# Expert sums added straight into the output rows, pads aimed at a spare row, in a graph-layer plus mixture-of-experts kernel

## The chip, the cores and the metric

The kernel runs on one core of one Trainium2 chip. The metric is the device time of one launch in microseconds (us), the median over several runs.

## What is computed

There are N = 1250 tokens of D = 1024 values. A sparse graph layer comes first, then a feed-forward layer with 8 experts of which each token uses 2. Cut to what matters:

```python
W = zeros((1024, 1024)).at[src, dst].add(edge_weight)          # 21250 edges
x = x + (layernorm(x) @ W.T + bias)
h = layernorm(x)
logits = h @ router_w.T                                        # (1250, 8)
top, experts = top_k(logits, 2); gate = softmax(top)
y[e] = gelu(h @ w1[e].T + b1[e]) @ w2[e].T + b2[e]             # 512 hidden values
x = x + sum over the token's two experts of gate * y[expert]
```

## The kernel before

**First half.** The tokens go in ten tiles of 128 rows (the last one overlaps its neighbour by 30 rows, which are masked out of the routing). Per tile, TensorE multiplies by the graph matrix, VectorE adds the residual and writes `x1`, and SyncE's queue stores `x1` in a tensor `acc` in device memory. The tile is normalized, stored in a tensor `rows`, and routed: `pick` marks each token's two experts over 8 columns, `mk` is the sum of the two marks, and `rank_slots` works out a place for each of the two choices in a table `lists`. A GpSimd scatter writes there an entry of four words: the token's number twice (word 0 for gathering, word 1 for adding) and the gate. Entries that no token fills are pads: word 0 is 0, word 1 is N plus a number below 128, the gate is 0.

**Between the halves.** After the last tile VectorE builds the table `ftab`, which tells for every chunk its expert and first entry, and then, per output tile, how many chunks must be added before the tile is complete (`needf`, `needed`, from a column `before` kept while ranking).

**Second half.** Each expert's entries are worked off in chunks of C = 336 rows, in SP = 3 parts of 128, 128 and 80 rows. With these inputs there are eight chunks, one per expert. In a chunk `i`:

- GpSimd gathers the chunk's rows two chunks ahead (`gather`), and TensorE transposes them one chunk ahead (`turn_rows`);
- TensorE does `layer1` (four groups of 24 matmuls) and `layer2` for each part (24 matmuls);
- ScalarE does gelu, VectorE splits values in a high and a low half (`split_h`, `low_rows`, `low_units`; the latter prepares the next expert's weights);
- VectorE adds the bias (`sum_y`, into `xln`), ScalarE multiplies by the gate (`gated`, into `yout`, whose places are called `xb` and `xln` in the rows);
- GpSimd adds the part to the token rows of `acc` by an indirect DMA with an add (`add_rows`, three a chunk, 24 in all), whose landing raises the semaphore `y_added[p]`.

The row numbers for these adds stand in `dest_i`. Before each chunk's adds GpSimd fills it (`take_dest`): it waits until all adds of the chunk before have landed, copies word 1, and moves the pads of parts 1 and 2 by 128 and 256, so that every pad of a chunk has a row of its own among the SP * 128 rows that `acc` has beyond N.

**End.** SyncE's queue, once it has loaded all weights, waits for `needed_done` and then goes over the ten output tiles: it loads three numbers from `needed`, waits for that many adds of each part, and copies 128 rows of `acc` to `out` by a DMA from device memory to device memory (lines 424 and 427). It then waits for all ten copies.

The order on each engine is that of the code; engines meet only through semaphores. TensorE's `turn_rows(0, p)` puts the first chunk's three transposes in `psT`, `psA` and `psW`.

Of the kernel before, what the change touches and what calls it, by code (L numbers as in the profile page):

```python
# [21 lines left out]
ALU = mybir.AluOpType  # L22
ACT = mybir.ActivationFunctionType
AX = mybir.AxisListType
# [11 lines left out]
E = 8  # L36
# [74 lines left out]
def build_program(nc, x, src, dst, edge_w, bias, router, w1u, w2u, b1, b2, c16, c32, ci, cl, out):  # L111
    ctx = ExitStack()
    with ctx:  # L113
# [10 lines left out]
        acc = nc.dram_tensor("acc", [N + SP * P, D], F32).ap()  # L124
# [82 lines left out]
        mk = sb("mk", [P, 2, E], F16)  # L207
# [10 lines left out]
        before = sb("before", [1, TILES + 1], F32)  # L218
        needf = sb("needf", [1, SP, TILES], F32)
        needed = sb("needed", [1, SP * TILES], I32)  # L220
# [3 lines left out]
        pad_shift = sb("pad_shift", [P, SP], I32)  # L224
# [19 lines left out]
        for name in """k32_in consts_in edges_in biases_in ffn_bias_in pads_set codes_set quant_done edges_turned  # L244
                       wtab_done range_turned range_done range_row hot_done hotl_done hoth_done
                       code1h_done code1h_used bank_done codeW_done plow_done tsum_done whigh_done wlow_done dve_passed pool_passed act_passed sp_passed
                       xln_done hi1_done lo1_done t1_done aggr_done
                       gnn_done x1_done stats_done xln2_done hi2_done lo2_done t2_done
                       router_done
                       nb_done exp_done gate_done mask_done rank_done slot_done count_done table_done needed_done  # L250
# [3 lines left out]
                       y_done dest_done out_done  # L254
                       xsT_copied c_edge c_rng c_st c_ln c_rt c_rk c_tab""".split():
            s[name] = sem(name)
# [63 lines left out]
        def _(sp):  # L320
# [53 lines left out]
            for t in range(TILES + 1):  # L374
# [8 lines left out]
                if u >= 0:  # L383
                    sp.wait_ge(S["x1_done"], u + 1)
                    sp.dma_start(acc[tile_start(u):tile_start(u) + P, :], x1[:, u % 2, :]).then_inc(x1_out[u % 2], 16)
# [46 lines left out]
        def _(pool):  # L432
# [100 lines left out]
            def take_dest(i):  # L533


                if not (isinstance(i, int) and i == 0):
                    for p in range(SP):
                        pool.wait_ge(y_added[p], 16 * i)
                    pool.sem_inc(S["pool_passed"], 1)
                pool.tensor_copy(dest_i[:], entry_column(i, 1)).then_inc(S["dest_done"], 1)  # L540
                pool.wait_ge(S["dest_done"], (SP + 1) * i + 1)
                pool.sem_inc(S["pool_passed"], 1)

                for p in range(1, SP):
                    pool.tensor_scalar(pad_shift[:, p:p + 1], dest_i[:, p:p + 1], float(N), float(P * p), ALU.is_ge, ALU.mult
                                       ).then_inc(S["dest_done"], 1)
                pool.wait_ge(S["dest_done"], (SP + 1) * i + SP)
                pool.sem_inc(S["pool_passed"], 1)
                pool.tensor_tensor(dest_i[:, 1:SP], dest_i[:, 1:SP], pad_shift[:, 1:SP], ALU.add).then_inc(S["dest_done"], 1)
                pool.wait_ge(S["dest_done"], (SP + 1) * i + SP + 1)  # L550
                pool.sem_inc(S["pool_passed"], 1)
# [21 lines left out]
            add_chunk(last, False)  # L573

# [211 lines left out]
        def _(dve):  # L786
# [5 lines left out]
            c_rk = Chain(dve, S["c_rk"], 5)  # L792
# [251 lines left out]
            def rank_slots(t, h):  # L1044
# [5 lines left out]
                c_rk.inc(dve.tensor_copy(before[0:1, t:t + 1], psK[0:1, E - 1:E]))  # L1050
# [15 lines left out]
            def route(t, h):  # L1066
# [15 lines left out]
                K(dve.tensor_tensor(mk[:, 0, :], pick[:, 0, :], pick[:, 1, :], ALU.add))  # L1082
                dve.tensor_tensor(mcum[:, 1 - h, :], mcum[:, h, :], mk[:, 0, :], ALU.add).then_inc(S["mask_done"], 1)
# [65 lines left out]
            c_tab.inc(dve.tensor_scalar(before[:, TILES:TILES + 1], counts[:, E - 1:E], 1.0, None, ALU.max))  # L1149
# [18 lines left out]
            for p, (first, _) in enumerate(PARTS):  # L1168
                T_(dve.tensor_scalar(needf[:, p, :], before[:, 1:TILES + 1], float(first), None, ALU.is_gt))
                for n in range(1, CHUNKS_OF_ONE):  # L1170
                    T_(dve.scalar_tensor_tensor(needf[:, p, :], before[:, 1:TILES + 1], float(C * n + first), needf[:, p, :],
                                                ALU.is_gt, ALU.add))
            dve.tensor_scalar(needed[:], needf[:].rearrange("p s t -> p (s t)"), cnts[:, 4, E - 2:E - 1], None, ALU.add
                              ).then_inc(S["needed_done"], 1)
# [26 lines left out]

            def low_units(e, first_chunk, units):
# [10 lines left out]
            def chunk(i, e, first_chunk, final):  # L1213
# [9 lines left out]
                low_units(e, first_chunk, range(5, 6))  # L1223
                sum_y(i, e, 0)
# [17 lines left out]
        def _(pe):  # L1242
# [102 lines left out]
            def rank(t, h):  # L1345
# [4 lines left out]
                pe.matmul(psK[:, 0:E], tri, mk[:, 0, :], start=True, stop=False)  # L1350
# [185 lines left out]
```

## Time and profile before

| | us |
|---|---|
| median of 3 runs | 539.92 (539.04 to 541.07) |
| the profiled execution | 540.26 |
| its span in the profile | 538.4 |
| TensorE busy | 426.2 (79%) |
| VectorE busy | 315.3 (59%) |
| ScalarE busy | 265.9 (49%) |
| GpSimd busy | 183.6 (34%) |

The span runs from the first to the last recorded event of the execution. The execution's own time is longer by what lies around the span. Busy time counts compute instructions; a DMA issue by GpSimd is counted as busy, one by SyncE or ScalarE is not. PE is TensorE, PEld its weight loads, DVE VectorE, ACT ScalarE, POOL GpSimd, SPq SyncE's queue.

### The profile page before, as it was taken

The numbers are of one execution on the slowest core, as the hardware profiler recorded it, in microseconds if no ns is written. First come the engines' busy times: TensorE is split into PE (matmuls) and PEld (weight loads), VectorE is DVE, ScalarE is ACT, GpSimd is POOL, SyncE is SP. The second block draws the span as 40 slices with busy tenths as digits, with TensorE's granted clock in tenths as the row PEclk, the third lists the DMA queues.
The fourth block names the chain that finished last, engine by engine and source line by source line (L and its number), as shares of the span: only waits on it lengthen the run. The fifth ranks groups of instructions, "written<-read, shape, count | busy, mean of one in ns | idle before, by whom it ended". The sixth has DMA issues, their size and how long they took to land. (4 is left out here: it accounts for less than half of the span.)

```text
span 538.4 us, 10045 instructions
## 1 busy us (share of the span) xinstructions
PE 426.2 (79%) x2622; PEld 253.6 (47%) x2623; DVE 315.3 (59%) x646; ACT 265.9 (49%) x419; POOL 183.6 (34%) x395
## 2 busy tenths in 40 slices
PE   1065878798999998207999999999999999999200
PEld 0043544354555554105656566565656656564100
DVE  3969996576888777554454746465474756622000
ACT  0559996144454433205647556494765649431100
POOL 5576000354656555333014141421424133121200
PEclk9999999999999999655999999999999999999755
DMA  4104423699899985328659598795949865240844
GB/s 173 29 12 114 109 73 75 148 328 330 252 257 270 244 212 151 114 46 292 223 126 322 152 282 269 182 301 148 322 157 288 268 175 147 39 63 8 178 152 147
DMA packets 39137, 96.60 MB, mean 179 GB/s; under 512 B 8956, under 2 KB 17934, under 8 KB 38926
## 3 DMA queue, kind: packets, MB, share of 16 engines
q1 hardware_dynamic: 26302, 67.63, 37.4%
q0 software_dynamic: 8224, 27.31, 24.0%
q10 hardware_dynamic: 4576, 1.24, 1.0%
q8 instruction: 16, 0.26, 0.2%
q14 instruction: 19, 0.16, 0.1%
HBM read 70.43 MB, written 26.85 MB: 181 GB/s over the span
## 5 line engine op out<-in xcount | busy, mean ns | idle before, releaser
L1435 PE MATMUL psW<-xTs,arena 128*128 128x336 f16 x768 | 112.3, 309 | 1.0 <-ACT xTs L732 1.0
L1435 PEld LDWEIGHTS psW<-xTs,arena 128*128 (+1 forms) x768 | 75.6, 98 | 37.3 <-issue 1.2
L1210 DVE SCALAR_TENSOR_TENSOR arena<-staging,arena 128x1024 f32 x56 | 66.1, 1222 | 45.6 <-ACT arena L751 45.4
L1454 PE MATMUL psA<-arena,xin 128*128 (+3 forms) x384 | 85.5, 379 | 0.0
L558 POOL DMA_INDIRECT acc<-xb,dest_i x16 | 25.6, 1599 | 125.3 <-ACT xb L739 125.3
L1454 PEld LDWEIGHTS psA<-arena,xin 128*128 128x128 f16 (+1 forms) x384 | 40.9, 107 | 38.6
L1301 PE MATMUL psA<-arena,xTs 128*128 128x512 f16 x240 | 55.2, 379 | 1.8 <-DMA arena<-staging 1.8
L1301 PE MATMUL psW<-arena,xTs 128*128 128x512 f16 x240 | 54.4, 379 | 2.8 <-issue 2.8
L751 ACT ACTIVATE arena<-staging 128x1024 f32 x56 | 56.0, 1047 | 0.1
L604 ACT ACTIVATE arena<-arena,whi 128x128 f16<-128x128 f16 x144 | 43.8, 391 | 16.0 <-DVE arena L882 16.0
L1277 PE MATMUL psW<-arena,xTs 128*128 x256 | 37.2, 290 | 17.1 <-issue 15.6
L1199 DVE SCALAR_TENSOR_TENSOR xln<-psA,arena 128x1024 f32<-128x1024 f32 (+1 forms) x16 | 19.6, 1223 | 43.2 <-PE psA L1454 43.2
L732 ACT CAST xTs<-psT 128x1024 f16<-128x1024 f32 (+1 forms) x22 | 20.0, 908 | 47.9 <-PE psT L1420 47.9
L1454 PE MATMUL psW<-arena,xin 128*128 (+1 forms) x192 | 42.7, 379 | 0.0
L1277 PEld LDWEIGHTS psW<-arena,xTs 128*128 128x128 f16 x256 | 25.2, 98 | 30.8 <-issue 22.6
L1301 PEld LDWEIGHTS psW<-arena,xTs 128*128 128x128 f16 x240 | 23.0, 97 | 28.4 <-issue 3.4
L1301 PEld LDWEIGHTS psA<-arena,xTs 128*128 128x128 f16 x240 | 22.6, 97 | 26.4 <-issue 2.2
L1420 PE MATMUL psT<-k,arena 128*128 128x128 f32 (+1 forms) x176 | 21.5, 267 | 13.0 <-DMA arena<-rows,gidx 13.0
L1183 DVE TENSOR_TENSOR xTs<-psT,xTs 128x1024 f16<-128x1024 f32 (+1 forms) x22 | 24.1, 1094 | 12.9 <-ACT xTs L732 12.9
L1260 PE MATMUL psT<-k,staging 128*128 128x128 f32 x160 | 22.9, 290 | 9.1 <-ACT staging L582 7.7
L1189 DVE TENSOR_TENSOR xin<-xin 128x336 f16<-128x336 f32 x32 | 15.7, 505 | 23.0 <-ACT xin L726 23.0
L1454 PEld LDWEIGHTS psW<-arena,xin 128*128 128x128 f16 x192 | 18.8, 98 | 21.1
(171 smaller groups left out, 596.8 us busy)
## 6 DMA issues: line engine op xcount, KB each, us to landing
staging<-w1u SPq DMA_DIRECT2D x32, 512.0 KB, 5.0
staging<-w2u SPq DMA_DIRECT2D x32, 512.0 KB, 6.0
xb<-bias SPq DMA_DIRECT2D x10, 512.0 KB, 8.6
xb<-x POOLq DMA_DIRECT2D x10, 512.0 KB, 8.7
acc<-arena SPq DMA_DIRECT2D x10, 512.0 KB, 7.8
rows<-staging SPq DMA_DIRECT2D x10, 512.0 KB, 3.3
out<-acc SPq DMA_DIRECT2D x9, 512.0 KB, 4.0
xin<-x SPq DMA_DIRECT2D x8, 512.0 KB, 5.4
```

What stands on the lines that cost most here:

```text
L558: pool.indirect_dma_start(acc, bass.IndirectOffsetOnAxis(ap=dest_i[0:n, p:p + 1], axis=0), yout[p][0:n], None, compute_op=ALU.add).then_in ...
L604: ins = act.activation(hot4[:, k, :], hot4[:, k, :], ACT.Copy, scale=w4[:, k:k + 1])
L732: act.copy(xsT[:, 0, :, first:first + n], place[:, :, 0:n]).then_inc(S["rows_hi"], 1)
L751: act.activation(to, staging[:, u, :], ACT.Copy, scale=SCALE).then_inc(S["hi_done"], 1)
L1183: dve.tensor_tensor(xsT[:, 1, :, first:first + n], place[:, :, 0:n], xsT[:, 0, :, first:first + n], ALU.subtract).then_inc(S["xsT_copied"], 1)
L1210: dve.scalar_tensor_tensor(base[:, 1, :], staging[:, u, :], SCALE, base[:, 0, :], ALU.mult, ALU.subtract).then_inc(S["lo_done"], 1)
L1260: ins = pe.transpose(psT[:, k, :], row_tile[:, k * P:(k + 1) * P], ident32)
L1277: ins = pe.matmul(to, code1h[:, r, k, c, :], hot4[:, :, c, :], start=(start and k % 2 == 0 and c == 0), stop=False, skip_group_check=True)
L1301: ins = pe.matmul(psG[h][:, b * HALF:(b + 1) * HALF].rearrange("p (s n) -> p s n", n=P), xT[:, h, part, k, :], wT[:, k, b * SHI // 2:(b + ...
L1420: ins = pe.transpose(place[:, k, 0:n], xs[0:n, p, k * P:(k + 1) * P], ident32[0:n, 0:n])
L1435: ins = pe.matmul(psH[:, f], slot[:, wpart, k // 2, cols], xsT[:, part, k, :], start=(k == 0 and part == 0 and wpart == 0), stop=(k == KB ...
L1454: ins = pe.matmul(psY[p][0:n, b, :], hT[:, part, f, first:first + n], slot[:, wpart, RING + f, b * HALF:(b + 1) * HALF], start=(f == 0 and ...
```

## The change

The tensor `acc` is gone. The `x1` tiles are stored in `out` itself, and the indirect DMAs add to rows of `out`. With it go the ten copies at the end, their loads and waits on SyncE's queue, and VectorE's work for them (`before`, `needf`, `needed`).

`out` has no rows beyond N for the pads. So VectorE works out for each partition and each expert a token of that partition that the expert lacks (`spare_row`): the largest token number among the ten tiles' tokens in that partition whose mark in `mk` is 0. To this end `mk` is kept for all ten tiles. Where a partition has none, a spare token of any other partition is taken, found by a transpose on TensorE, a maximum, and a matmul with ones that spreads it over the partitions. A pad adds its zeros to that row. `spare_done` and `spare_turned` order these steps, and TensorE waits for `spare_done` to reach 3 before it uses `psA` for the first chunk's rows.

`dest_i` is now filled by VectorE (`set_dest`), in each chunk ahead of `sum_y` of part 0: it waits for the chunk's entries and for all adds of the chunk before, multiplies "is a pad" by the expert's column of `spare_row`, and adds this to word 0, which is 0 for a pad. GpSimd waits for `dest_done` in place of doing this itself, and at the very end waits until the last adds have landed.

```diff
-        acc = nc.dram_tensor("acc", [N + SP * P, D], F32).ap()
...
-                    sp.dma_start(acc[tile_start(u):tile_start(u) + P, :], x1[:, u % 2, :]).then_inc(x1_out[u % 2], 16)
+                    sp.dma_start(out[tile_start(u):tile_start(u) + P, :], x1[:, u % 2, :]).then_inc(x1_out[u % 2], 16)
...
-            def added(t):
-                columns = [within(TILES * p + t, TILES * p, TILES * p + TILES - 1) for p in range(SP)]
-                chunks_needed = [sp.value_load(needed[0:1, bass.ds(column, 1)], min_val=E - 1, max_val=CHUNKS_MAX)
-                                 for column in columns]
-                for p in range(SP):
-                    sp.wait_ge(y_added[p], 16 * chunks_needed[p])
-                    sp.sem_inc(S["sp_passed"], 1)
-
-            sp.wait_ge(S["needed_done"], 1)
-            with sp.Fori(0, TILES - 1) as t:
-                added(t)
-                start = within(P * t, 0, N - P)
-                sp.dma_start(out[bass.ds(start, P), :], acc[bass.ds(start, P), :]).then_inc(S["out_done"], 16)
-            start = P * (TILES - 1)
-            added(TILES - 1)
-            sp.dma_start(out[start:N, :], acc[start:N, :]).then_inc(S["out_done"], 16)
-            sp.wait_ge(S["out_done"], 16 * TILES)
...
-                pool.indirect_dma_start(acc, bass.IndirectOffsetOnAxis(ap=dest_i[0:n, p:p + 1], axis=0), yout[p][0:n], None,
+                pool.indirect_dma_start(out, bass.IndirectOffsetOnAxis(ap=dest_i[0:n, p:p + 1], axis=0), yout[p][0:n], None,
...
-                take_dest(i)
+                pool.wait_ge(S["dest_done"], 2 * i + 2)
+                pool.sem_inc(S["pool_passed"], 1)
...
+            for p in range(SP):
+                pool.wait_ge(y_added[p], 16 * last + 16)
+                pool.sem_inc(S["pool_passed"], 1)
...
-                c_rk.inc(dve.tensor_copy(before[0:1, t:t + 1], psK[0:1, E - 1:E]))
...
+            dve.wait_ge(S["mask_done"], TILES)
+            c_tab.inc(dve.tensor_scalar(tokens[:], kdest[:].rearrange("p (t a) -> p t a", a=4)[:, :, 0], 1.0, None, ALU.add))
+            T_(dve.tensor_scalar(others[:], mk[:].rearrange("p t e -> p (t e)"), 0.0, None, ALU.is_equal))
+            T_(dve.tensor_tensor(tokens[:], tokens[:], k32[:, S_MASK:S_MASK + TILES], ALU.mult))
...
+            c_tab.inc(dve.tensor_scalar(spare_row[:, 1, :], psR[:, 0:E], float(C), tokens[:, 0:1], ALU.is_gt, ALU.mult))
+            T_(dve.tensor_reduce(spare_row[:, 0, :], others[:].rearrange("p (t e) -> p e t", e=E), AX.X, ALU.max))
...
+            def set_dest(i, e):
+
+                dve.wait_ge(S["ents_in"], 16 * (i + 1))
+                if not (isinstance(i, int) and i == 0):
+                    for p in range(SP):
+                        dve.wait_ge(y_added[p], 16 * i)
+                        dve.sem_inc(S["dve_passed"], 1)
+                entry = ents[:, bass.ds(i & 3, 1), :, :].rearrange("p a s n -> p (a s) n")
+                dve.scalar_tensor_tensor(pad_shift[:], entry[:, :, 1], float(N),
+                                         spare_row[:, 1, bass.ds(e, 1)].to_broadcast([P, SP]), ALU.is_ge, ALU.mult
+                                         ).then_inc(S["dest_done"], 1)
+                dve.wait_ge(S["dest_done"], 2 * i + 1)
+                dve.sem_inc(S["dve_passed"], 1)
+                dve.tensor_tensor(dest_i[:], entry[:, :, 0], pad_shift[:], ALU.add).then_inc(S["dest_done"], 1)
...
+            pe.wait_ge(S["spare_done"], 1)
+            pe.transpose(psA[0:E, 0, 0:P], spare_row[:, 0, :], ident32).then_inc(S["spare_turned"], 1)
+            pe.wait_ge(S["spare_done"], 2)
+            pe.matmul(psA[:, 0, P:P + E], ones[0:E, :], any_diag[:], start=True, stop=True).then_inc(S["spare_turned"], 1)
...
                         pe.wait_ge(S["b1T_done"], 1)
+                        pe.wait_ge(S["spare_done"], 3)
```

Two places in the engines' order. TensorE's queue between the last tile and the first chunk, before (the matmul with `b1rows` is the last of the first half; the rest turns the first chunk's gathered rows):

```order
L1402 MATMUL psW<-mcum,k 128x8 [waits mask_done]
L1407 MATMUL psA<-k,b1rows 128x32 [waits x1_done,b1_in]
L1420 MATMUL psT<-k,arena 128x128 [waits xs_in0]
L1420 MATMUL psT<-k,arena 128x128 x7
L1420 MATMUL psA<-k,arena 128x128 [waits b1T_done,xs_in1]
L1420 MATMUL psA<-k,arena 128x128 x7
L1420 MATMUL psW<-k,arena 128x80 [waits xs_in2]
```

and the same place now:

```order
L1395 MATMUL psW<-mcum,k 128x8 [waits mask_done]
L1400 MATMUL psA<-k,b1rows 128x32 [waits x1_done,b1_in]
L1402 MATMUL psA<-k,spare_row 8x128 [waits spare_done]
L1404 MATMUL psA<-any_diag,k 128x8 [waits spare_done]
L1418 MATMUL psT<-k,arena 128x128 [waits xs_in0]
L1418 MATMUL psT<-k,arena 128x128 x7
L1418 MATMUL psA<-k,arena 128x128 [waits spare_done,b1T_done,xs_in1]
L1418 MATMUL psA<-k,arena 128x128 x7
L1418 MATMUL psW<-k,arena 128x80 [waits xs_in2]
```

Two small operations with a wait each have come in front of the first chunk's transposes, and the second group of transposes waits for one more semaphore.

VectorE's queue in the loop over the chunks, between the sixth unit of the next expert's weights and the bias of part 0, before:

```order
L1210 SCALAR_TENSOR_TENSOR arena<-staging,arena 128x1024
L1206 UNCONDITIONAL_BRANCH
L1194 ISA
L1195 REGISTER_ALU [waits l2_done]
L1195 ISA
L1199 REGISTER_ALU [waits y_done,ffn_bias_in]
L1199 ISA
L1199 SCALAR_TENSOR_TENSOR xln<-psA,arena 128x1024
```

and now:

```order
L1198 UNCONDITIONAL_BRANCH
L1181 REGISTER_ALU
L1184 REGISTER_ALU [waits ents_in]
L1187 REGISTER_ALU [waits y_added0,y_added1,y_added2]
L1187 ISA
L1187 REGISTER_ALU
L1187 ISA
L1187 SCALAR_TENSOR_TENSOR pad_shift<-ents,spare_row 128x3
L1190 ISA
L1192 ISA [waits dest_done]
L1192 TENSOR_TENSOR dest_i<-ents,pad_shift 128x3
L1171 ISA
```

The two operations on `pad_shift` and `dest_i`, with their waits, stand between the two large ones; the bias of part 0 (`xln<-psA,arena 128x1024`) follows four rows later.

## Rows read from the trace of the kernel before

**Rows 1.** The page: its first line, the span.
```profile
span 538.4 us, 10045 instructions
```

**Rows 2.** The chain that ended last, in order of time: start, length (us), what ran.
```profile
239.60 6.53 DMA arena<-rows,gidx
...
250.18 15.37 PE psW L1435 x96
...
283.40 13.68 PE psW L1435 x96
...
309.74 5.18 PE psA L1454 x24
...
501.80 1.23 DVE xln L1199
```

**Rows 3.** Timeline 500 to 540 us: start, length (us), engine, line, what; idle before it.
```profile
499.92 1.54 POOL L558 DMA_INDIRECT acc<-xb,dest_i  x1 [3.39 <-ACT xb L739]
...
501.63 29.93 SPq L424 DMA_DIRECT2D out<-acc  x9
...
505.12 1.43 POOL L558 DMA_INDIRECT acc<-xln,dest_i  x1 [3.65 <-ACT xln L739]
534.35 0.60 SPq L427 DMA_DIRECT2D out<-acc  x1
```

**Rows 4.** Waits of SyncE's queue: total us, times, longest.
```profile
SPq L418 <- DMA acc<-xb,dest_i: 61.3, 1, 61.3
...
SPq L113 <- DMA out<-acc: 3.0, 1, 3.0
```

**Rows 5.** The tensor acc, window 534 to 538 us: the landing of the last copy.
```profile
DMA to landing us min/median/max: 3.6/3.6/3.6
```

**Rows 6.** The tensor acc, window 475.5 to 476.5 us: the seventh chunk's last add, its landing.
```profile
DMA to landing us min/median/max: 5.1/5.1/5.1
```

**Rows 7.** The same, window 505 to 506 us: the last add of all, its landing.
```profile
DMA to landing us min/median/max: 7.4/7.4/7.4
```

**Rows 8.** Line 558: the adds of part 2, and the landings of all 24.
```profile
L558 POOL DMA_INDIRECT acc<-xln,dest_i x8: 1425/1486/1500, 288.1 to 505.1; - x8
...
DMA to landing us min/median/max: 5.1/6.6/7.6
```

**Rows 9.** Two stretches: length, PE, PEld, DVE, ACT, POOL busy (count), PEclk, DMA share, GB/s.
```profile
475.91:481.01 5.10, 5.10 (x38) 3.50 (x36) 1.01 (x2) 2.02 (x4) 1.43 (x1) 1.00 0.50 71
505.12:512.52 7.40, 0.00 (x0) 0.00 (x0) 0.00 (x0) 0.00 (x0) 1.42 (x1) 0.55 0.89 255
```

**Rows 10.** Timeline 228 to 250 us: before the first chunk.
```profile
229.32 0.31 PE L1407 MATMUL psA<-k,b1rows 32*128 32x32 f32 x1
...
231.30 0.42 DVE L1153 TENSOR_TENSOR arena<-k,cnts 1x256 f32<-1x256 f32 x1
...
234.09 0.18 DVE L1165 SCALAR_TENSOR_TENSOR ftab<-tf 1x31 int32<-1x31 f32 x1
234.19 0.15 DVE L1169 TENSOR_SCALAR needf<-before 1x10 f32<-1x10 f32 x1
...
236.50 0.23 DVE L1173 TENSOR_SCALAR needed<-needf,cnts 1x30 int32<-1x30 f32 x1
...
245.68 1.22 DVE L1183 TENSOR_TENSOR xTs<-psT,xTs 128x1024 f16<-128x1024 f32 x1 [8.95 <-ACT xTs L732]
...
246.17 1.97 PE L1420 MATMUL psA<-k,arena 128*128 128x128 f32 x8 [1.57 <-DMA arena<-rows,gidx]
```

**Rows 11.** Timeline 288 to 305 us: second chunk, GpSimd and VectorE.
```profile
288.08 1.50 POOL L558 DMA_INDIRECT acc<-xln,dest_i  x1 [0.30 <-issue]
...
294.91 0.18 POOL L540 COPY dest_i<-ents 128x3 int32 x1 [5.34 <-DMA acc<-xln,dest_i]
...
300.46 1.23 DVE L1210 SCALAR_TENSOR_TENSOR arena<-staging,arena 128x1024 f32 x1
...
303.61 1.23 DVE L1199 SCALAR_TENSOR_TENSOR xln<-psA,arena 128x1024 f32<-128x1024 f32 x1 [1.92 <-PE psA L1454]
```

More of the change, by code:

```diff
@@ L206, in build_program @@
         pick = sb("pick", [P, 2, E], F32)
-        mk = sb("mk", [P, 2, E], F16)
+        mk = sb("mk", [P, TILES, E], F16)
         mcum = sb("mcum", [P, 2, E], F16)
@@ L217, in build_program @@
         last_two = sb("last_two", [1, 2], I32)
-        before = sb("before", [1, TILES + 1], F32)
-        needf = sb("needf", [1, SP, TILES], F32)
-        needed = sb("needed", [1, SP * TILES], I32)
+        tokens = sb("tokens", [P, TILES], F32)
+        others = sb("others", [P, TILES * E], F32)
+        spare_row = sb("spare_row", [P, 2, E], F32)
+        any_row = sb("any_row", [E, 1], F32)
+        any_diag = sb("any_diag", [E, E], F16)
         ents = sb("ents", [P, 4, SP, 4], I32)
@@ L223, in build_program @@
         dest_i = sb("dest_i", [P, SP], I32)
-        pad_shift = sb("pad_shift", [P, SP], I32)
+        pad_shift = sb("pad_shift", [P, SP], F32)
         b1rows = sb("b1rows", [E * FB, P], F32)
@@ L249, in build_program @@
                        router_done
-                       nb_done exp_done gate_done mask_done rank_done slot_done count_done table_done needed_done
+                       nb_done exp_done gate_done mask_done rank_done slot_done count_done table_done spare_done spare_turned
                        rws_done lists_set mcum_zero gidx_done b1_in b1_turned b1T_done
@@ L253, in build_program @@
                        l2_done rows_hi
-                       y_done dest_done out_done
+                       y_done dest_done
                        xsT_copied c_edge c_rng c_st c_ln c_rt c_rk c_tab""".split():
@@ L531, in _ @@
                 pool.wait_ge(x1_out[h], 16 * (TILES // 2))
[L533 to L551, printed above, removed]
             def add_rows(i, p):
@@ L791, in _ @@
             c_rt = Chain(dve, S["c_rt"], 11)
-            c_rk = Chain(dve, S["c_rk"], 5)
+            c_rk = Chain(dve, S["c_rk"], 4)
             def bn(src_tile, kind):
@@ L1081, in route @@
                     dve.wait_ge(S["mask_done"], t)
-                K(dve.tensor_tensor(mk[:, 0, :], pick[:, 0, :], pick[:, 1, :], ALU.add))
-                dve.tensor_tensor(mcum[:, 1 - h, :], mcum[:, h, :], mk[:, 0, :], ALU.add).then_inc(S["mask_done"], 1)
+                K(dve.tensor_tensor(mk[:, t, :], pick[:, 0, :], pick[:, 1, :], ALU.add))
+                dve.tensor_tensor(mcum[:, 1 - h, :], mcum[:, h, :], mk[:, t, :], ALU.add).then_inc(S["mask_done"], 1)
                 dve.wait_ge(S["exp_done"], t + 1)
@@ L1148, in _ @@
             T_(dve.tensor_tensor_scan(cnts[:, 4, :], cnts[:, 3, :], cnts[:, 2, :], 0.0, ALU.mult, ALU.add))
-            c_tab.inc(dve.tensor_scalar(before[:, TILES:TILES + 1], counts[:, E - 1:E], 1.0, None, ALU.max))
             for k in range(2):
@@ L1166, in _ @@
                                      ALU.mult, ALU.add).then_inc(S["table_done"], 1)
[L1168 to L1174, printed above, removed]
+            dve.wait_ge(S["mask_done"], TILES)
@@ new lines, in _ @@
+            c_tab.inc(dve.tensor_scalar(spare_row[:, 1, :], psR[:, 0:E], float(C), tokens[:, 0:1], ALU.is_gt, ALU.mult))
+            T_(dve.tensor_reduce(spare_row[:, 0, :], others[:].rearrange("p (t e) -> p e t", e=E), AX.X, ALU.max))
+            T_(dve.scalar_tensor_tensor(spare_row[:, 1, :], spare_row[:, 0, :], 0.0, spare_row[:, 1, :], ALU.is_equal, ALU.mult))
+            dve.tensor_tensor(spare_row[:, 0, :], spare_row[:, 0, :], spare_row[:, 1, :], ALU.add).then_inc(S["spare_done"], 1)
+            dve.wait_ge(S["spare_turned"], 1)
@@ new lines, in _ @@
+            T_(dve.tensor_reduce(any_row[:], psA[0:E, 0, 0:P], AX.X, ALU.max))
+            dve.tensor_scalar(any_diag[:], k32[0:E, S_ID:S_ID + E], any_row[:, 0:1], None, ALU.mult).then_inc(S["spare_done"], 1)
+            dve.wait_ge(S["spare_turned"], 2)
+            T_(dve.scalar_tensor_tensor(spare_row[:, 1, :], spare_row[:, 0, :], 0.0, psA[:, 0, P:P + E], ALU.is_equal, ALU.mult))
+            T_(dve.scalar_tensor_tensor(spare_row[:, 1, :], spare_row[:, 0, :], -1.0, spare_row[:, 1, :], ALU.add, ALU.add))
@@ L1177, in _ @@
+            dve.engine_nop().then_inc(S["spare_done"], 1)
             last = dve.value_load(last_two[0:1, 1:2], min_val=E - 1, max_val=CHUNKS_MAX - 1)
@@ L1223, in chunk @@
                 low_units(e, first_chunk, range(5, 6))
+                set_dest(i, e)
                 sum_y(i, e, 0)
@@ L1349, in rank @@
                     pe.wait_ge(S["slot_done"], t)
-                pe.matmul(psK[:, 0:E], tri, mk[:, 0, :], start=True, stop=False)
+                pe.matmul(psK[:, 0:E], tri, mk[:, t, :], start=True, stop=False)
                 pe.matmul(psK[:, 0:E], ones, mcum[:, h, :], start=False, stop=True).then_inc(S["rank_done"], 1)
```

2 lines of the change are left out of this document (added).

## The prediction

> **What bounds the kernel now.** I first read the chain that ended last, to see which engine sets the pace [rows 2]. From the landing of the first chunk's rows on it is TensorE alone: each chunk spends 13.68 us in layer 1 (the first one 15.37) and 5.18 us in each part of layer 2, with nothing between. The chain's last pieces are the bias of part 2 on VectorE at 501.80, the gate on ScalarE and the last add. The reader is to see that this chain is over some 30 us before the span of 538.4 us ends [rows 1]: it follows work of the engines, and the end of this kernel is a queue of copies.
>
> So the second view is the timeline of the end [rows 3]. The copies on SyncE's queue (nine on line 424, one on line 427) start at 501.63 and the last starts at 534.35, so 3.6 us lie between two on the average: (534.35 - 501.63) / 9. GpSimd issues the last add at 505.12, in the middle of the second copy. The third view, SyncE's waits, tells what released the row of copies: a wait of 61.3 us for an add into `acc`, and then only 3.0 us for the last copy at the very end [rows 4]. In between the copies waited for no add that the profile shows. The last copy lands 3.6 us after its issue [rows 5], at 537.95, and the span ends 0.45 us later.
>
> The adds' landings come from the rows of `acc` and of line 558, all counted from the start of the issue. The very last add, beside copies (the 16 DMA engines busy 0.89 of that time), landed after 7.4 us, at 512.52 [rows 7, 9]. The same add of the chunk before, also 80 rows and with no copy and no gather beside it, landed after 5.1 us [rows 6], with the DMA engines busy 0.50 [rows 9]. Over all 24 adds it is 5.1 to 7.6, median 6.6 [rows 8].
>
> **The end of the span.** Removed are ten copies and their loads. What is left to wait for is the last add. Nothing ahead of 505.12 depends on the copies: the last layer 2 ends on TensorE before 501.80, and bias, gate and issue follow. So the span ends at 505.12 + landing + 0.45, the last being what SyncE needed after its last landing; I take it for GpSimd too, since it went on at 294.91 after the add issued at 288.08: with the median landing of 6.6 that is 0.2 us behind it, of the same size [rows 8, 11]. For the landing I take 5.1 and not 7.4: the add is the twin of the one in rows 6, and what stood beside the 7.4 is just what the change takes away. Bounds: 5.1 and 7.6. Below 5.1 there is no row of an add; 3.6 for a plain copy of 98 rows [rows 5] is the nearest row on that side.
>
> **The spare rows, before the first chunk.** Removed on VectorE is the stretch from 234.19 to 236.73, 2.5 us [rows 10]. Added are twelve operations. An operation on a few columns takes about 0.2 us with its wait; one of 256 columns takes 0.42, one of 10 takes 0.15 [rows 10], so one of 80 columns takes about 0.25. Eight operations up to the first `spare_done`, three of them with 80 columns: 5 * 0.2 + 3 * 0.25 = 1.75, so at about 236.0. TensorE's transpose about 0.3 (that of `b1rows` took 0.31 [rows 10]), then a maximum over 128 columns and a product, 0.5, a small matmul, 0.3, two more operations and the nop, 0.6: `spare_done` is 3 at about 237.7. The bound from above is 0.42 for each of the twelve and 0.31 for each matmul, 5.7 us, so 239.9. Who waits for it: TensorE's second group of transposes, which starts at 246.17 when a gather lands, and VectorE itself, idle for 8.95 us before 245.68 [rows 10]. There is cover of at least 5.8 us on either side. Cost: nothing. Were the cover gone, each us would cost one.
>
> `before` goes from each of the ten tiles, one tiny operation ahead of the ranking; with the 0.15 of the smallest operation shown it is 1.5 us at most if all of it were on the path, but TensorE works on through the tiles; I take 0 and keep 0.7 of it for the range.
>
> **`dest_i` on VectorE.** GpSimd loses four small operations a chunk; it is idle ahead of each add anyway. VectorE gets two, about 0.4 us with their links, plus about ten rows of register work and waits, each at most 0.15 like the smallest operation in rows 10, so 0.4 to 1.9. They come after the sixth weight unit, which ends at 301.69 in the second chunk, and before the bias of part 0 at 303.61, where VectorE is idle for 1.92 us waiting for TensorE [rows 11]. They fit. If they didn't, the bias would be late; it ends at 304.84 and TensorE needs its place in `psA` again at 309.74 [rows 2, 11], so another 4.9 us are covered.
>
> The wait that comes with it is the serious part: VectorE now stands still, with `sum_y`, the next rows and the next weights behind it, until the chunk before has landed all its adds. In the second chunk GpSimd saw the landing at 294.91 and VectorE comes to this point at 301.69: cover 6.8 us, and 4.9 more before TensorE notices. Cost: nothing.
>
> **The sum.** 505.12 + 5.1 + 0.45 = 510.67 for the span. The profiled execution is 1.86 us longer than its span (540.26 - 538.4), which gives 512.5, and it stands 0.34 above the median of the runs. Forecast: **512.2 us**, a gain of 27.7.
>
> A page of the Trainium skill would put the landing elsewhere. "DMA: Bandwidth & Descriptors", section "Anatomy of one DMA", fits a DMA by software descriptors with about 2.0 us fixed plus bytes over 436 GB/s; for 80 rows of 4 KB that is an estimate of 2.8 us. The rows show 5.1 from the start of an issue that itself takes about 1.4 us [rows 3, 6], so 3.7 behind the issue. By the page the sum would be 0.9 us lower, by the rows it is 512.2.
>
> **The rivals.**
>
> *The last add lands late all the same.* The 7.4 us need not come from the copies; the median of 6.6 was reached by adds that had no copies beside them, though gathers and weight loads. Then the end is 1.5 to 2.5 us later: 513.7 to 514.7. Against it: the twin at 5.1. Chance 0.2.
>
> *The last add lands sooner than any before it.* With all queues empty it could come near the plain copy's 3.6 us: 510.7. The page above speaks for this; 24 adds at 5.1 or more speak against it. Chance 0.05.
>
> *TensorE starts the first chunk at another clock.* Its first layer 1 took 1.7 us longer than the later ones [rows 2] after a long idle time. The two small operations in that idle time, or another moment of starting, could move this by 1.7 us either way: 510.5 or 513.9. Chance 0.05.
>
> *VectorE's wait for the adds takes the place of the copies.* The mechanism: adds to rows of `out` land much later than those to `acc` did, because pads now meet rows in use or for another reason in device memory. A landing of L us after 288.08 reaches TensorE when L is over 301.69 - 288.08 + 1.9 + 4.9, less 0.6 for the work itself, about 19.8. Beyond it each us costs one in each of seven chunks, and at the end all of L - 5.1 counts. The gain of 27.7 is used up when 7 (L - 19.8) + L - 5.1 = 27.7, at L = 21.4 us, about three times the largest landing seen, 7.6; only beyond that is the kernel slower (at 22 us: 5 us slower, 545). Against it: copies of 128 rows into `out` and `acc`'s own adds show nothing slow. Chance 0.03.
>
> *It saves nothing, as the end is set by something else.* If the span had another tail beneath the copies, the time would be about 540. But no engine has work after the last add at 505.12 + 1.43 [rows 3], so 0.01.
>
> The forecast itself has 0.66.
>
> **How the numbers follow.** The likeliest case has 512.2 with the runs' own spread of about 1 us either way. The range goes from 510.7, the sooner landing (the 0.7 from the tiles and half of a faster clock lie within it too), up to 515.6, the landing of 7.6 with 0.9 of the runs' spread on top. It leaves out a sooner landing and a faster clock together, the slow adds and the end that does not move. What the measurement can tell from no change is about 0.5%, 2.7 us. Faster by more: 0.66 + 0.2 + 0.05 + 0.05 = 0.96; within 0.5%: 0.01; slower: 0.03 or less.
>
> **What would show each step.** Right: no copies, the last add issued at 505 and landing near 510.2, the span at 510.7; VectorE's new operations on `spare_row` over by 238 and TensorE's second group of transposes still released by the gather; the chunks 31.5 us apart as before; `pad_shift` in VectorE's idle time ahead of the bias, with no wait on an add charged to it. Wrong: TensorE idle before `psA` in the first or the fourth group of a chunk, VectorE's idle time ahead of `pad_shift` ended by a DMA, landings above 10 us.

## The result: 518.4 us, faster by 4.0%, and 6 us above the forecast

| | us |
|---|---|
| before, median of 4 runs | 540.50 (539.04 to 542.11) |
| changed, median of 4 runs | 518.38 (517.80 to 519.64) |
| changed over before | 0.9596, 95% interval 0.9578 to 0.9614 |
| changed, the profiled execution | 519.64, span 517.8 |

The direction and the nature of the gain were as predicted. The forecast was 512.2 with a range of 510.7 to 515.6, and the measured time is outside it. The page of the changed kernel, its span, its busy shares and what it moved in device memory:

```profile
span 517.8 us, 9804 instructions
...
PE 430.0 (83%) x2624; PEld 255.3 (49%) x2625; DVE 317.3 (61%) x650; ACT 266.1 (51%) x419; POOL 168.4 (33%) x363
...
HBM read 65.31 MB, written 21.73 MB: 168 GB/s over the span
```

The end first, against [rows 3]. The timeline from 500 us on (start, length, engine, line, what, idle before it) has no copies, and the last add is GpSimd's at 506.15:

```profile
500.96 1.55 POOL L521 DMA_INDIRECT out<-xb,dest_i  x1 [3.47 <-ACT xb L707]
502.83 1.22 DVE L1176 SCALAR_TENSOR_TENSOR xln<-psA,arena 80x1024 f32<-80x1024 f32 x1 [3.95 <-PE psA L1452]
504.18 1.15 ACT L707 ACTIVATE xln<-xln,ents 80x1024 f32<-80x1024 f32 x1 [4.02 <-DVE xln L1176]
506.15 1.41 POOL L521 DMA_INDIRECT out<-xln,dest_i  x1 [3.64 <-ACT xln L707]
```

The rows of `out` for that add, with its landing counted from the start of the issue, answer to [rows 7]:

```profile
L521 POOL DMA_INDIRECT out<-xln,dest_i x1: 1411/1411/1411, 506.1 to 506.1; - x1
...
DMA to landing us min/median/max: 4.9/4.9/4.9
```

It landed after 4.9 us where 5.1 were forecast, so at 511.05. But the span ends at 517.8, 6.75 us later and not 0.45. In that stretch no engine computes and no DMA moves (length; PE, PEld, DVE, ACT, POOL busy; granted clock; DMA share; GB/s):

```profile
511.10:517.80 6.70, 0.00 (x0) 0.00 (x0) 0.00 (x0) 0.00 (x0) 0.00 (x0) 0.50 0.00 0
```

What fills it stands under line 113, the end of the kernel's block, among instructions that the page does not count as busy (operation, times, min/median/max ns, first and last start in us):

```profile
L113 POOLq EVENT_SEMAPHORE  x2: 17/17/17, 517.7 to 517.7; - x2
L113 SPq DRAIN  x1: 7/7/7, 438.4 to 438.4; - x1
...
L113 DVEq DRAIN  x1: 1259/1259/1259, 502.8 to 502.8; - x1
L113 ACTq DRAIN  x1: 996/996/996, 504.4 to 504.4; - x1
L113 POOLq DRAIN  x1: 6447/6447/6447, 511.2 to 511.2; - x1
```

GpSimd's closing drain begins at 511.2, when its wait for the last adds is over, and takes 6447 ns; all engines meet for the end of the program behind it. Half a microsecond of end was forecast, and it is a drain of 6.4 us. The same view of the kernel before:

```profile
L113 POOLq DRAIN  x1: 10897/10897/10897, 504.9 to 504.9; - x1
...
L113 SPq DRAIN  x1: 7/7/7, 538.2 to 538.2; - x1
```

There the drain was even longer, 10.9 us, from 504.9 to 515.8, and it lay under the copies, which ended at 538. The chain of [rows 2] even ends in it; the rows shown there stop short of this last piece (start, length; the chain counts of the drain only what passed until the issue beside it was over):

```profile
504.89 1.65 POOLq L113
```

The stretch before the first chunk, against [rows 10]: the work on the spare rows, from the first operation to the last, TensorE's two small operations in it, and the two rows that might have had to wait for it.

```profile
234.97 0.15 DVE L1135 TENSOR_SCALAR tokens<-kdest 128x10 f32<-128x10 int32 x1
...
236.41 0.17 DVE L1144 TENSOR_TENSOR spare_row<-spare_row 128x8 f32<-128x8 f32 x1
...
236.63 0.37 PE L1402 MATMUL psA<-k,spare_row 128*8 128x128 f32 x1 [6.18 <-DVE spare_row L1144]
...
237.63 0.18 PE L1404 MATMUL psA<-any_diag,k 8*128 8x8 f16 x1 [0.63 <-DVE any_diag L1147]
...
238.04 0.17 DVE L1150 SCALAR_TENSOR_TENSOR spare_row<-spare_row 128x8 f32<-128x8 f32 x1
...
246.63 1.23 DVE L1160 TENSOR_TENSOR xTs<-psT,xTs 128x1024 f16<-128x1024 f32 x1 [8.42 <-ACT xTs L700]
...
247.03 1.97 PE L1418 MATMUL psA<-k,arena 128*128 128x128 f32 x8 [1.48 <-DMA arena<-rows,gidx]
```

And the second chunk on VectorE, against [rows 11]:

```profile
301.50 1.22 DVE L1202 SCALAR_TENSOR_TENSOR arena<-staging,arena 128x1024 f32 x1
302.64 0.15 DVE L1187 SCALAR_TENSOR_TENSOR pad_shift<-ents,spare_row 128x3 f32 x1
303.03 0.16 DVE L1192 TENSOR_TENSOR dest_i<-ents,pad_shift 128x3 int32<-128x3 f32 x1 [0.23 <-DVE pad_shift L1187]
304.57 1.22 DVE L1176 SCALAR_TENSOR_TENSOR xln<-psA,arena 128x1024 f32<-128x1024 f32 x1 [1.38 <-PE psA L1452]
```

The chain, against [rows 2]: the gather that starts the first chunk, its layer 1, the second chunk's and the last one's.

```profile
240.46 6.52 DMA arena<-rows,gidx
...
251.04 15.55 PE psW L1433 x96
...
284.44 13.68 PE psW L1433 x96
...
473.57 13.68 PE psW L1433 x96
```

The chunks are 31.5 us apart as before ((473.57 - 284.44) / 6 = 31.52). The first one starts 0.86 us later than in the profile before and takes 0.18 us longer, so that the last add is issued 1.03 us later; e4 below shows that such differences are scatter between executions.

### The profile page after: what moved, and what is told of

Same layout as the page of the kernel before. It is cut to its first block, busy times and chain, and to the rows that moved or that the text cites. A ratio compares the mean times of both kernels' runs of the same rounds, so it can differ in the third digit from the quotient of the medians.

```text
span 517.8 us, 9804 instructions
## 1 busy us (share of the span) xinstructions
PE 430.0 (83%) x2624; PEld 255.3 (49%) x2625; DVE 317.3 (61%) x650; ACT 266.1 (51%) x419; POOL 168.4 (33%) x363
## 4 chain that ended last, share of the span: by engine, by line
PE 49%; DMA 1%; ACT 0%; POOL 0%; DVE 0%; issue 0%; POOLq 0%; ACTq 0%
PE psW L1433 21%; PE psA L1452 16%; PE psW L1452 8%; PE psT L1418 3%; DMA arena<-rows,gidx 1%; PE psA L1418 0%; POOL out L521 0%; DVE xln L1176 0%; ACT xln L707 0%; PE psW L1418 0%; ACT xTs L700 0%; ACTq L707 0%; POOLq L540 0%; POOLq L541 0%; POOLq L520 0%
## 5 line engine op out<-in xcount | busy, mean ns | idle before, releaser
L521 POOL DMA_INDIRECT out<-xb,dest_i x16 | 25.1, 1572 | 179.6 <-ACT xb L707 179.6
L1294 PE MATMUL psW<-arena,xTs 128*128 128x512 f16 x240 | 56.1, 387 | 2.7 <-issue 2.7
L1270 PE MATMUL psW<-arena,xTs 128*128 x256 | 38.6, 299 | 16.3 <-issue 13.9
L1270 PEld LDWEIGHTS psW<-arena,xTs 128*128 128x128 f16 x256 | 26.1, 102 | 30.6 <-issue 22.3
L1294 PEld LDWEIGHTS psW<-arena,xTs 128*128 128x128 f16 x240 | 23.4, 99 | 29.6 <-issue 5.4
L636 ACT CAST xTs<-psT 128x1024 f16<-128x1024 f32 x10 | 10.1, 1012 | 34.3 <-PE psT L1253 34.2
```

What stands on the lines that cost most here:

```text
L521: pool.indirect_dma_start(out, bass.IndirectOffsetOnAxis(ap=dest_i[0:n, p:p + 1], axis=0), yout[p][0:n], None, compute_op=ALU.add).then_in ...
L1270: ins = pe.matmul(to, code1h[:, r, k, c, :], hot4[:, :, c, :], start=(start and k % 2 == 0 and c == 0), stop=False, skip_group_check=True)
L1294: ins = pe.matmul(psG[h][:, b * HALF:(b + 1) * HALF].rearrange("p (s n) -> p s n", n=P), xT[:, h, part, k, :], wT[:, k, b * SHI // 2:(b + ...
```

## The experiments

Each time is a median, each ratio is against the kernel before on the same chip, with its 95% interval. The changed kernel is the base unless another is named.

| kernel | us | over before |
|---|---|---|
| e4, the changed kernel again | 518.21 | 0.9592 (0.9572 to 0.9612) |
| e1, last waits on SyncE | 514.07 | 0.9522 (0.9504 to 0.9540) |
| e3, before without copies (output incomplete) | 514.43 | 0.9529 (0.9513 to 0.9546) |
| e2, early drain | 512.39 | 0.9490 (0.9472 to 0.9508) |
| e5, three early drains | 512.41 | 0.9486 (0.9457 to 0.9516) |
| e8, early drain and waits on SyncE | 511.77 | 0.9476 (0.9448 to 0.9505) |
| e9, a drain per chunk | 511.76 | 0.9467 (0.9440 to 0.9494) |
| e10, two drains behind landings | 511.40 | 0.9476 (0.9451 to 0.9501) |
| e6, row numbers at the chunk's head | 534.73 | 0.9899 (0.9869 to 0.9928) |
| e7, before with an early drain | 539.79 | 1.0007 (0.9989 to 1.0026) |

### e1: the last waits on SyncE

```diff
             add_chunk(last, False)
-            for p in range(SP):
-                pool.wait_ge(y_added[p], 16 * last + 16)
-                pool.sem_inc(S["pool_passed"], 1)
...
                 load_bias(e)
+            last = sp.value_load(last_two[0:1, 1:2], min_val=E - 1, max_val=CHUNKS_MAX - 1)
+            for p in range(SP):
+                sp.wait_ge(y_added[p], 16 * last + 16)
+                sp.sem_inc(S["sp_passed"], 1)
```

> The changed kernel with one edit: the waits for the last adds stand on SyncE's queue, not on GpSimd's, so that GpSimd reaches its closing drain as soon as the last add is issued. Theory (the closing drain of GpSimd takes its time from where it begins): the drain of 6.4 us runs beside the landing of the last add (4.9 us) instead of behind it, the gap between landing and end falls from 6.7 to about 3.3 us, and the time from 518.4 to about 515. Rival (the 6.4 us are what GpSimd needs after a landing, drain or not): the end stays 6.7 us behind the landing, 518.4. Rival (the missing 6 us are not in the end at all but in the work on the spare rows or the row numbers): no change either.

514.07 us, 4.1 below e4. The last add of this profile, and the closing drain:

```profile
500.99 1.41 POOL L526 DMA_INDIRECT out<-xln,dest_i  x1 [3.64 <-ACT xln L709]
```

```profile
L113 POOLq DRAIN  x1: 8331/8331/8331, 500.8 to 500.8; - x1
```

The drain's entry begins at the last issue and ends at 509.1. The add landed 4.9 us after 500.99, at 505.9, so the drain ends 3.2 us behind the landing in place of 6.6. Part of it now runs beside the landing. Both rivals fall: the end follows the place of the drain, and the loss does not lie in the spare rows or the row numbers.

### e2: an early drain

```diff
             add_chunk(second_last, False)
+            pool.drain()
             add_chunk(last, False)
```

> The changed kernel with one added instruction: a drain of GpSimd's queue in its idle time ahead of the last chunk's adds. Theory A (a drain has a fixed length): both drains take about 6.4 us, the early one hidden, the time stays 518.4. Theory B (its length goes with what GpSimd has issued since the drain before): the early one takes 6 us or more, the closing one falls to 1 us or less, and the time goes to about 513. Theory C (it lasts until the software DMAs in flight have landed): the early one ends with the landing of the seventh chunk's last add, the closing one, behind the landing, would be near 0, which 6.4 us in the changed kernel already speak against.

512.39 us. The early drain, in GpSimd's idle time of 17.6 us between the seventh chunk's last add and the eighth's first, and the closing one, still behind the landing:

```profile
L538 POOLq DRAIN  x1: 8332/8332/8332, 475.3 to 475.3; - x1
```

```profile
L113 POOLq DRAIN  x1: 298/298/298, 510.1 to 510.1; - x1
```

Theory B holds: the closing drain fell from 6.4 to 0.3 us and the time from 518.2 to 512.4, by nearly as much (5.8 us for 6.1). A drain has no fixed length; it costs for what GpSimd has done since the drain before, and in GpSimd's idle time it cost nothing. This kernel's time is the forecast of 512.2 within 0.2 us, and piece by piece its profile fits the sum within half a microsecond: the last add is issued at 504.71 (505.12 forecast), lands after 5.2 us (5.1), and the span of 510.6 ends 0.7 us later (0.45). That the whole comes within 0.2 is partly luck, as these differences cancel.

### e3: the kernel before without its copies

```diff
             sp.wait_ge(xs_in[0], 16)
+            for h in range(2):
+                sp.wait_ge(x1_out[h], 16 * (TILES // 2))
+            sp.dma_start(out[0:P, :], acc[0:P, :]).then_inc(S["out_done"], 16)
...
-            sp.wait_ge(S["needed_done"], 1)
-            with sp.Fori(0, TILES - 1) as t:
-                added(t)
-                start = within(P * t, 0, N - P)
-                sp.dma_start(out[bass.ds(start, P), :], acc[bass.ds(start, P), :]).then_inc(S["out_done"], 16)
-            start = P * (TILES - 1)
-            added(TILES - 1)
-            sp.dma_start(out[start:N, :], acc[start:N, :]).then_inc(S["out_done"], 16)
-            sp.wait_ge(S["out_done"], 16 * TILES)
+            last = sp.value_load(last_two[0:1, 1:2], min_val=E - 1, max_val=CHUNKS_MAX - 1)
+            for p in range(SP):
+                sp.wait_ge(y_added[p], 16 * last + 16)
+                sp.sem_inc(S["sp_passed"], 1)
+            sp.wait_ge(S["out_done"], 16)
```

> The kernel before with the ten copies left out (one early copy of 128 rows stands for them, so the output lacks the expert sums and nearly all rows): adds still go to the second array, GpSimd still works out the row numbers, no spare rows. SyncE waits for the last adds as in e1_wait_on_sync. Theory (all that the change brings besides the end costs nothing): the same time as e1_wait_on_sync within 1 us, about 515. Rival (spare rows, row numbers on VectorE or adds into the output cost something): this kernel is faster than e1_wait_on_sync by that much, up to 3 us if the whole miss beyond the drain's exposed part lay there.

514.43 us, the same as e1 (514.07) within 0.4 us; the interval of each ratio leaves about 0.9 us either way. Its closing drain is that of e1 too:

```profile
L113 POOLq DRAIN  x1: 8286/8286/8286, 502.6 to 502.6; - x1
```

So spare rows, row numbers on VectorE and adds into `out` cost nothing that these runs can measure, and the whole gain is that of the copies. The last add, 80 rows into `acc` with no copies beside it, landed here after 4.8 us, where it took 7.4 in the kernel before: the copies had lengthened it.

### e4: the changed kernel again

> The changed kernel as it is, for comparison on the same chip: 518.4 by all theories, its first chunk starting between 246 and 247.5 us. If the 0.8 us by which the changed kernel was late before the first chunk is scatter between executions, this profile or those of the other kernels will show it gone; if it is due to the change, it is here and in e1 and e2 and not in e3.

518.21 us. Its closing drain has the same length to the nanosecond:

```profile
L113 POOLq DRAIN  x1: 6447/6447/6447, 509.7 to 509.7; - x1
```

Its first chunk's layer 1 starts at 248.34 (246 to 247.5 was expected), in e1 at 247.58, in e2 at 248.69, in e3 at 247.95, in the two profiles shown at 250.18 (before) and 251.04 (changed). e3, without the spare rows, starts between those with them, and the changed kernel itself differs by 2.7 us between its two profiles; the 0.86 us are scatter. So is the length of that first layer 1: 13.85 to 16.80 us over twelve profiles, against 13.68 for all later ones, where the granted clock is 1.00, its upper level. It is 13.85 in a kernel with the spare rows (e1) and in one without (e7), 15.4 in two without (the kernel before, e3) and 15.5 to 16.8 in the others, which all have them. The one at 13.85 shows that TensorE's two small operations do not force the slow start; whether they make it likelier, twelve profiles don't tell.

### e5: three early drains

```diff
+            pool.drain()
             pool.wait_ge(S["lists_set"], 16)
...
             gather(1)
+            pool.drain()
             pool.wait_ge(S["table_done"], 1)
...
             add_chunk(second_last, False)
+            pool.drain()
             add_chunk(last, False)
```

> The kernel of e2_drain_early with two more drains of GpSimd, each in idle time: one ahead of the ten tiles (since the start it has done 60 copies and some 15 small operations, and issued one DMA), one behind the first six gathers (since the drain before: about 130 small operations, 9 plain and 20 scatter DMAs, 6 gathers), the third as in e2 (since then: 18 gathers, 21 adds, few operations), the closing one behind 3 adds. Theory B1 (a drain costs by the software DMAs since the last one): below 0.5, about 3, about 3 us besides what it waits for the issue ahead of it, and 0.3 at the end. Theory B2 (by GpSimd's compute operations): about 2, 4 and below 0.5. Theory B3 (a fixed 6.4 us wherever more than a few DMAs went before): 0.3, 6.4, 6.4, 0.3. The time by all of them is that of e2, 512.4, as all but the last stand in idle time.

512.41 us. The three, each from its own line:

```profile
L484 POOLq DRAIN  x1: 1459/1459/1459, 48.3 to 48.3; - x1
```

```profile
L511 POOLq DRAIN  x1: 8780/8780/8780, 251.3 to 251.3; - x1
```

```profile
L540 POOLq DRAIN  x1: 6772/6772/6772, 476.2 to 476.2; - x1
```

The first is no cost: GpSimd's copies, which the drain waits for, end at 49.6, and the drain at 49.8. So compute operations, 64 copies among them (the 60 of the expectation was a miscount), leave nothing to drain that shows, and theory B2 falls. The other two begin before the last DMA issue ahead of them is over and end behind its landing, so their own length cannot be read off: inconclusive between B1 and B3, which is why e10 puts a wait for the landings ahead of each.

### e6: the wait for the adds at the chunk's head

```diff
             def chunk(i, e, first_chunk, final):
 
+                set_dest(i, e)
                 low_units(e, first_chunk, range(0, 3))
...
-                set_dest(i, e)
                 sum_y(i, e, 0)
```

> The changed kernel with VectorE's work on the row numbers, and its wait for the adds of the chunk before, moved from ahead of the bias of part 0 to the head of the chunk. My theory (the wait costs nothing in the changed kernel only because of the place it has): VectorE stands still until the last add lands, about 11 us into a chunk, where it now starts on the weights after 6; weights, the halves of h and so layer 2 come 5 to 6 us late, TensorE loses 2 to 5 us in each of six chunks, the time is 530 to 548. Rival (VectorE has slack for it anywhere): 518 to 520.

534.73 us, 16.5 above e4. VectorE's waits (total us, times, longest), and the second chunk:

```profile
DVE pad_shift L1187 <- DMA out<-xln,dest_i: 68.2, 7, 11.1
```

```profile
288.36 1.48 POOL L521 DMA_INDIRECT out<-xln,dest_i  x1 [0.30 <-issue]
...
296.03 0.16 DVE L1187 SCALAR_TENSOR_TENSOR pad_shift<-ents,spare_row 128x3 f32 x1 [11.05 <-DMA out<-xln,dest_i]
...
297.05 3.50 DVE L1202 SCALAR_TENSOR_TENSOR arena<-staging,arena 128x1024 f32 x3 [0.45 <-ACT arena L719]
...
301.10 7.04 PE L1452 MATMUL psA<-arena,xin 128*128 x24 [2.83 <-DVE xin L1166]
```

The add issued at 288.36 lands and VectorE goes on at 296.03; the next expert's weights start at 297.05, 13.5 us after the chunk's first matmul at 283.56 (6.3 us in the changed kernel, so they are 7.2 us late where 5 to 6 were expected), and part 0 of layer 2 on TensorE takes 7.04 us in place of 5.34 in this view, after 2.8 us of idle time for the halves of h. The prediction's step that the wait costs nothing where it stands is so tested from the other side. With the wait at the head, the second chunk is 4.7 us longer than 31.5 and the five after it 2.3 to 2.6 us each; in the last one TensorE goes from layer 1 to layer 2 without a stop.

### e7: the kernel before with an early drain

```diff
             add_chunk(second_last, False)
+            pool.drain()
             add_chunk(last, False)
```

> The kernel before with one added instruction, the early drain of e2 at the same place. Theory (the closing drain was there all along, hidden behind the copies): the closing drain gets shorter than its 10.9 us, and the time does not change, 539.7 within 1 us. Rival (the drain is something that only the changed kernel has, or the copies waited for GpSimd's engine): the closing drain stays as long, or the time falls by several us.

539.79 us, no change.

```profile
L113 POOLq DRAIN  x1: 7421/7421/7421, 502.4 to 502.4; - x1
```

The closing drain fell from 10.9 to 7.4 us with no measurable effect on the time. It ends at 509.8, just behind the last add's landing, which here, beside copies, took 7.0 us from 502.6. So the drain was there and was hidden.

### e8: both remedies

The edits of e1 and e2 together.

> Both remedies on the changed kernel: early drain, and the waits for the last adds on SyncE. With the early drain the closing one took 0.3 us behind the landing, so running it beside the landing can bring no more than 0.3: 512.1 to 512.4. Rival (the two add up): 508 to 509.

511.77 us, 0.3 below the expected 512.1 to 512.4; the intervals of e2 and e8 overlap, and the remedies do not add up.

```profile
L113 POOLq DRAIN  x1: 5207/5207/5207, 505.0 to 505.0; - x1
```

With little to do, the drain lasts until the last add has landed (from 505.0 to 510.2, for an add issued at 505.2 that landed after 4.8 us): a drain also waits for the DMAs in flight.

### e9: a drain behind each chunk

```diff
+            def drained(n):
+
+                for p in range(SP):
+                    pool.wait_ge(y_added[p], 16 * n)
+                    pool.sem_inc(S["pool_passed"], 1)
+                pool.drain()
...
                 add_chunk(i, True)
+                drained(i + 1)
             add_chunk(second_last, False)
+            drained(last)
             add_chunk(last, False)
```

> The changed kernel with GpSimd waiting for a chunk's adds to land and then draining, after each of the first seven chunks, in the 17 us in which it is idle anyway. Each drain then stands behind a landing and shows only its own length, after 6 software DMAs (the first after 60, the last after 3). Theory B1 (cost by the software DMAs since the last drain, in proportion, 6.4 us for 81): the first 4 to 5, the following ones about 0.5, the closing one 0.3. Theory B4 (cost that grows steeply and then hardly, as 5.1 us behind the issue for 39 DMAs in e5 against 6.7 for 78 in e2 suggests): the following ones 1 to 3. The time is that of e2 by both, about 512.4, since the drains end before the next chunk's first add; rival: they delay the first add and the time grows.

511.76 us. The first drain alone (42 DMAs before it: 10 plain, 20 scatters, 9 gathers, 3 adds; the 60 of the expectation was a miscount, as was its 81 for the whole kernel: 10 plain, 20 scatters, 24 gathers and 24 adds are 78), then all seven, then the closing one:

```profile
L529 POOLq DRAIN  x1: 3507/3507/3507, 295.2 to 295.2; - x1
```

```profile
L529 POOLq DRAIN  x7: 287/536/3507, 295.2 to 481.3; - x7
```

```profile
L113 POOLq DRAIN  x1: 287/287/287, 510.5 to 510.5; - x1
```

The five between take 536 to 541 ns each, for 3 gathers and 3 adds; the last of the seven and the closing one, for 3 adds each, 287. That is theory B1; B4 falls.

### e10: two drains, each behind the landings

```diff
             gather(1)
+            for p in range(SP):
+                pool.wait_ge(xs_in[p], 32)
+            pool.drain()
...
             add_chunk(second_last, False)
+            for p in range(SP):
+                pool.wait_ge(y_added[p], 16 * last)
+                pool.sem_inc(S["pool_passed"], 1)
+            pool.drain()
             add_chunk(last, False)
```

> The drains of e5 behind the first six gathers and ahead of the last chunk, now each behind a wait for the landings, so that their lengths are their own: 36 software DMAs before the one, 39 before the other. Theory B1 (in proportion): 2.9 and 3.1. Theory B3 (fixed length): 6.4 and 6.4. Theory B4 (steep, then flat): 4 to 6 each. The time is that of e2, about 512.4.

511.40 us.

```profile
L512 POOLq DRAIN  x1: 3017/3017/3017, 258.2 to 258.2; - x1
```

```profile
L544 POOLq DRAIN  x1: 3240/3240/3240, 479.9 to 479.9; - x1
```

```profile
L113 POOLq DRAIN  x1: 295/295/295, 509.2 to 509.2; - x1
```

3.02 us for 36 DMAs, 3.24 for 39, close to the 2.9 and 3.1 of theory B1; B3 falls. Together, always behind a landing:

| software DMAs since the last drain | drain, us | per DMA, us |
|---|---|---|
| 3 | 0.287 to 0.295 | 0.10 |
| 6 | 0.536 | 0.089 |
| 36 | 3.017 | 0.084 |
| 39 | 3.240 | 0.083 |
| 42 | 3.507 | 0.084 |
| 78 (changed kernel, e4) | 6.447 | 0.083 |

It is a line, about 0.08 us for each DMA that GpSimd has issued since its drain before. By the kinds (10 plain, 20 scatters and 6 gathers before the one drain of e10, 18 gathers and 21 adds before the other) there is no difference to be seen. Nor does it go by the rows that were moved: those 36 DMAs have 4512 rows and the 39 have 4368, but the drain behind the 39 is the longer one.

e2, e5, e8, e9 and e10 all beat both kernels. They lie between 511.4 and 512.4 with intervals that overlap; which of them is best is not settled, and the simplest is e2, one instruction.

## Why the prediction was wrong

**The end of the span: this step failed.** "The last being what SyncE needed after its last landing; I take it for GpSimd too" gave 0.45 us, backed by how fast GpSimd went on after a landing. It goes on as fast here (from the landing at 511.05 to 511.2), but then the block's closing drain follows, which for SyncE takes 7 ns and for GpSimd 6447. The term, from 511.05 to 517.8, measured 6.75 us in place of 0.45. The span of this profile is 7.1 us above the forecast of 510.67: 6.3 by this term, 1.0 by the later issue of the last add, and 0.2 less by its landing. The medians, 518.4 and 512.2, differ by 6.2. e2 shows the cause: it takes that work out of the end and leaves all else, and the time is 512.4.

**"No engine has work after the last add"**, under the rival that the end is set by something else, was false already of the kernel before: GpSimd's drain ran there for 9.3 us behind the end of the last issue. This rival got a chance of 0.01, and it was argued from the timeline of [rows 3], which does not show drains; the prediction's list of the chain's last pieces passed over the piece on line 113 behind them. In its form (it saves nothing) it was indeed wrong; but a second tail beneath the copies was what took back 6 of 28 us.

**The landing** was right: 4.9 us for 5.1. The rule of the Trainium skill ("DMA: Bandwidth & Descriptors", section "Anatomy of one DMA") put it at an estimated 2.8 us behind the issue; the add took 4.9 - 1.4 = 3.5 here, so the trace sides with the twin row.

**The copies**: gone, and e3 shows them alone to be the gain. **Spare rows**: from 234.97 to 238.21, 3.2 us for the 3.5 forecast, and TensorE's transposes at 247.03 and VectorE's at 246.63 were released as before, with over 8 us to spare. **Row numbers**: pad_shift and dest_i take 0.15 and 0.16 us at 302.64 and 303.03, and the bias begins at 304.57 after TensorE as before; the two operations fit in the 1.9 us. **The wait for the adds** appears nowhere in VectorE's waits: ahead of `pad_shift` there is only 0.2 us of issue, once. e6 shows what it would cost elsewhere.

**The rivals**: adds into `out` landed after 4.9 to 7.7 us with a median of 6.4, as those into `acc` did [rows 8]. The first layer 1 does vary by up to 3 us over the profiles (13.85 us at a granted clock of 1.00, 16.80 at 0.82), within the 1.7 either way that this rival allowed; but the changed kernel alone had 15.55 and 16.80, so this is no effect of the change that these profiles show.

## What to carry to other kernels

When a long tail goes, look at everything that ended beneath it, and not only at busy engines: drains and waits at the end of the block stand in the trace under their own line with a start and a length. Before the last work of an engine that has issued many software DMAs, put a drain where that engine idles anyway; here one instruction was worth 5.8 us. And if an engine's queue only has to wait for a landing at the end, let another engine wait, so that the closing work runs beside it (4.1 us here, not on top of the other).

## What the runs showed of the hardware

- GpSimd's drain costs about 0.08 us for every DMA it has issued since its drain before (0.29 us after 3, 6.45 after 78), with no difference between kinds to be seen; 64 small copies add nothing that shows. The DMAs that SyncE issued leave its own drain at 7 ns.
- The Trainium skill says in "VectorE: DVE Perf Modes", section "The DRAIN you can't avoid", that the drains before and after a kernel take about 12 ns on all five engines. At the start of this program they took 7 to 10 ns on four engines and 172 on GpSimd, and at the end of the block 7 on SyncE and 6447 on GpSimd; the measurement decides.
- If DMAs are in flight, the drain also lasts until they have landed (e8), and then about half of its own length still follows: 3.2 us behind the landing in e1 and e3 (78 DMAs), 3.1 in e2's early drain (75), 1.7 in e5's third (39), 1.5 in its second (35), 0.2 in e8 (3). Why half, no run shows.
- In the kernel before, with copies beside it, the drain ended 9.3 us behind the last issue and 3.3 behind the landing, about as far behind it as in e1, so the copies appear to have lengthened it only through the later landing.
